# A decoder layer on one core: preparation joined to the attention block, stacked transfers regrouped, projection pairs split, ternary weights on another engine, another chunk order

**Profile.** One profiled execution on the slowest core, in us unless ns is written; L12 is line 12 of the kernel. 1 busy time (PEld: TensorE's weight loads), 2 busy tenths in 40 slices (PEclk: granted clock), 3 DMA queues, 4 the chain that ended last, 5 costly groups with the idle time before them and its releaser, 6 DMA issues. The chain is left out here.

```text
span 1117.5 us, 20747 instructions
## 1 busy us (share of the span) xinstructions
PE 951.5 (85%) x7237; PEld 657.5 (59%) x7237; DVE 822.0 (74%) x1470; ACT 594.6 (53%) x1677; POOL 447.5 (40%) x808
## 2 busy tenths in 40 slices
PE   0284889898989898976747799999999999999985
PEld 0263666767777676753424466666666666666653
DVE  7654998888888889897678977757566665657443
ACT  0333888888887878796635565232223332332221
POOL 0000223232322223232337754756657484756321
PEclk9987999999999999998679899999999999999988
DMA  9247543444343544346028864555355443554000
GB/s 365 74 110 219 149 116 102 141 105 144 98 132 92 139 111 127 112 130 163 21 65 238 212 182 111 123 142 123 104 123 128 123 124 92 122 122 119 10 20 20
DMA packets 83064, 138.38 MB, mean 124 GB/s; under 512 B 9776, under 2 KB 58992, under 8 KB 77584
## 3 DMA queue, kind: packets, MB, share of 16 engines
q1 hardware_dynamic: 82960, 137.06, 44.9%
HBM read 103.38 MB, written 16.86 MB: 108 GB/s over the span
## 5 line engine op out<-in xcount | busy, mean ns | idle before, releaser
L649 ACT ACTIVATE probs<-ps_s,neg_bias 128x256 f32<-128x256 f32 x512 | 236.1, 474 | 86.1 <-DVE neg_bias L821 85.5
L1112 PE MATMUL ps_c<-w_qkv,prod_hi 128*128 128x512 f16 (+3 forms) x1024 | 218.6, 303 | 22.2 <-DVE gated L1320 15.7
L1255 POOL TENSOR_TENSOR prod_lo<-prod,prod_hi 128x1024 f16<-128x1024 f32 x64 | 143.3, 2246 | 148.6 <-ACT prod_hi L1195 119.1
L813 DVE TENSOR_REDUCE row_max<-ps_s 128x4 f32<-128x1024 f32 x128 | 156.2, 1220 | 48.6 <-PE ps_s L463 47.9
L474 PE MATMUL ps_p<-x_halves,w_qkv 128*128 128x256 f16 x1344 | 160.1, 277 | 21.4 <-DVE qk L827 21.4
L1155 PE MATMUL ps_h<-y_hi,w_qkv 128*128 128x256 f16 x704 | 161.3, 276 | 1.4 <-DVE y_lo L1352 1.4
L1155 PE MATMUL ps_h<-y_lo,w_qkv 128*128 128x256 f16 x704 | 161.2, 275 | 0.0
L474 PEld LDWEIGHTS ps_p<-x_halves,w_qkv 128*128 128x128 f16 x1344 | 132.6, 99 | 41.7 <-DVE qk L827 24.2
L1112 PEld LDWEIGHTS ps_c<-w_qkv,prod_hi 128*128 128x128 f16 x1024 | 99.8, 99 | 87.5 <-issue 23.5
L1112 PE MATMUL ps_c<-w_qkv,prod_lo 128*128 128x512 f16 (+3 forms) x512 | 149.1, 304 | 0.0
L1363 DVE SCALAR_TENSOR_TENSOR g<-h,ffn_scal,ps_h 128x256 f32<-128x256 f32 x88 | 42.0, 477 | 132.0 <-ACT h L1222 132.0
(11 more groups left out here) (192 smaller groups left out, 1721.9 us busy)
## 6 DMA issues: line engine op xcount, KB each, us to landing
stack<-qk SPq DMA_DIRECT2D x384, 64.0 KB, 2.1
x_halves<-in_ctx_gate SPq DMA_DIRECT2D x16, 1024.0 KB, 9.3
xT<-in_ctx_gate SPq DMA_DIRECT2D x16, 1024.0 KB, 7.0
w_chunk<-in_wffn SPq DMA_DIRECT2D x8, 1056.0 KB, 6.2
w_chunk<-in_wffn SPq DMA_DIRECT2D x33, 256.0 KB, 5.2
toeplitz<-filt_halves_dram SPq DMA_DIRECT2D x8, 1024.0 KB
w_qkv<-toeplitz SPq DMA_DIRECT2D x32, 256.0 KB, 3.5
x_stage<-in_xT SPq DMA_DIRECT2D x4, 1024.0 KB, 9.0
```

The lines of the kernel that those rows point to most:

```text
L649: ins = act.activation(probs[:, slot % 4, w, s, :], ps_s[:, 2 * (slot % 2) + w, s, :], ACT.Exp, bias=neg_bias[:, slot % 2, w, s:s + 1], sc ...
L813: dve.tensor_reduce(row_max[:, hp], ps_s[:, 2 * hp:2 * hp + 2], AX, ALU.max).then_inc(max_done, 1)
L1112: ins = pe.matmul(ps_c[:, n % 2, mb * P:D], x[:, h % 2, cols].rearrange("p g i j -> p (g i j)"), toep[:, h % TOEP_SLOTS, half, 0:D - mb * ...
L1255: pool.tensor_tensor(prod_lo[:, h % 2, at], prod[:, h % 2, at], prod_hi[:, h % 2, at], ALU.subtract).then_inc(lo_ready, 1)
```

**Starting point.**

| | before |
|---|---|
| time, median of 3 runs | 1119.28 us (1118.06 to 1120.47) |
| the profiled execution, its own time | 1119.32 us |
| its span in the trace | 1117.5 us |
| PE busy | 951.5 us (85%) |
| VectorE (DVE) busy | 822.0 us (74%) |
| ScalarE (ACT) busy | 594.6 us (53%) |
| GpSimd (POOL) busy | 447.5 us (40%) |
| DMA | 138.38 MB, mean 124 GB/s |

**Task.**

```python
def _L0_attn_ref(x, q1_w, k1_w, q2_w, k2_w, v_w, o_w, lambda_param):
    q1, k1, q2, k2, v = (heads(x @ w.T) for w in (q1_w, k1_w, q2_w, k2_w, v_w))
    attn1 = softmax(q1 @ k1.T / sqrt(32))
    attn2 = softmax(q2 @ k2.T / sqrt(32))
    return merge((attn1 - lam * attn2) @ v) @ o_w.T

def ternary_quant(w):
    s = jnp.mean(jnp.abs(w))
    return jnp.clip(jnp.round(w / s), -1.0, 1.0) * s

x = _layernorm(x + _L0_attn_ref(x, ...))
x = _layernorm(x + _L0_xattn_ref(x, k, bias, ctx, ctx, 8))   # 32 filters, length 512, as Toeplitz products
x = _layernorm(x + _L0_ffn_ref(x, w1, w3, w2))               # silu(x w1q) * (x w3q), then w2q; hidden width 1365
```

**Modification.** The block `prepare` is gone; its loads, maxima and splits stand at the head of the attention block, and the maxima are reduced and turned into scales in three rounds (filters, lambda, x and the first two weights; the next two; the last two). The first batch's projections are ordered by pair kind, each waiting for its own weight halves; the loads of the next x, of the first feed-forward chunk and of the first context chunks are issued ahead of the stack's transfers, and the first Toeplitz transfer behind them. The weight columns are reordered on the host so that three transfers a block (12 a step) fill the stack in place of twelve (48 a step). A projection pair is made in two halves, the first at the end of an even slot, the second behind the scores of the odd slot; its two copies move by one slot. The feed-forward weights come three pieces to a transfer, with one triple prefetched in the attention block and two at the start of the third, and become ternary by two ScalarE operations (round by adding 1.5 x 2^23, then the sign), with none on VectorE. Of the last tile but one, six chunks are spread by 1.5 units and five stand behind the convolution; for the last tile one of the two halves is normalized by VectorE and the other by GpSimd. The Toeplitz tensor is stored with its two halves side by side.

```diff
-def prepare(nc, t, d):
-    with ExitStack() as ctx:
...
-            for i in range(6):
-                dve.wait_ge(w_loaded[i], 16)
-                ch.then(dve.tensor_reduce(part_max[:, CQ1 + i:CQ1 + i + 1], staged(i), AX, ALU.max, apply_absolute_value=True))
-            dve.nop().then_inc(max_ready, 1)
-            dve.wait_ge(all_max, 1)
...
-PIECE_SLOTS = 4
+PIECE_SLOTS = 3
...
+STACK_HALVES = (slice(0, 3, 2), slice(0, 4, 3), slice(1, 3))
+PHASES = (slice(CK, CK1 + 1), slice(CQ2, CK2 + 1), slice(CV, CO + 1))
...
-                        for j in range(PER_BLK):
-
-                            for row, halves in enumerate((slice(0, 3, 2), slice(0, 4, 3), slice(1, 3))):
-                                sp.dma_start(stack[HD * row:HD * row + HD, :, blk, j, :, :],
-                                             qk[HD * j:HD * j + HD, blk % 2, halves, :, :]).then_inc(stacked, 16)
+                        for row, halves in enumerate(STACK_HALVES):
+                            sp.dma_start(stack[HD * row:HD * row + HD, blk, :, :, :, :], qk[:, blk % 2, halves, :, :]).then_inc(stacked[blk], 16)
...
+            sp.dma_start(filt, d["filt"]).then_inc(filt_loaded, 16)
+            sp.dma_start(lam[:], d["lam"].rearrange("(o h) -> o h", o=1).broadcast_to([P, H])).then_inc(lam_loaded, 16)
+            for k in range(X_PIECES):
+                sp.dma_start(x_stage[:, x_piece(k)], d["xT"][:, x_piece(k)]).then_inc(x_loaded[k], 16)
+            for i in range(6):
+                sp.dma_start(staged(i), d["wproj"][:, i, :]).then_inc(w_loaded[i], 16)
+            sp.dma_start(xT[:, 1, :], d["xT"][:, KC * S:2 * KC * S]).then_inc(xT_loaded, 16)
+            sp.dma_start(w_chunk[:], d["wffn"][:, :, 0:CHUNK]).then_inc(chunk_loaded, 16)
+            for c in range(3):
+                load_ctx(c)
+            for p in range(PAIRS):
+                w, blk = p // NBLK, p % NBLK
+                sp.wait_ge(qk_lo, p + 1)
+                for row, halves in enumerate(STACK_HALVES):
+                    sp.dma_start(stack[HD * row:HD * row + HD, blk, :, :, w, :], qk[:, blk % 2, halves, w, :]).then_inc(stacked[blk], 16)
...
+            toeplitz(0)
             steps(sp, step, drain)
...
+            def project_half(n, at, p, i):
+
+                blk, w_at = p // 2, p % 2 * 2
+                if i == 0:
+                    wait(pe, qk_lo, n * PAIRS + p)
+                for c in range(KC):
+                    for k, (w, x) in enumerate(((w_hi, x_hi), (w_hi, x_lo), (w_lo, x_hi))):
+                        ins = pe.matmul(ps_p[:, i, :], w4(w, w_at + i)[:, c, blk * P:blk * P + P], x[:, at, c * S:c * S + S],
+                                        start=(c == 0 and k == 0), stop=(c == KC - 1 and k == 2))
+                if i == 1:
+                    ins.then_inc(qk_done, 1)
...
-                    if now["project"] and slot % 2 == 0:
-
-                        blk, w_at = slot // 4, slot % 4
-
-                        wait(pe, qk_lo, n * PAIRS + slot // 2 if now["attend"] else slot // 2 - 3)
-                        for i in range(2):
...
+                    if now["project"] and slot % 2 == 1:
+                        project_half(n, 1 - par, slot // 2, 1)
                     if now["project"] and slot == V_FIRST:
...
                         ins.then_inc(tr_done, 1)
+                    if now["project"] and slot % 2 == 0:
+                        project_half(n, 1 - par, slot // 2, 0)
...
+            pe.wait_ge(x_lo_ready, 2)
+            for p in range(PAIRS):
+                w_at, blk = p // NBLK * 2, p % NBLK
+                wait(pe, qk_lo, p - 3)
+                for i in range(2):
+                    pe.wait_ge(t["w_lo_ready"], w_at + i + 1)
...
+            weight_max(0)
+            weight_max(1)
+            dve.nop().then_inc(max_ready, 1)
+            weight_max(2)
+            scale_of(0)
+            weight_max(3)
+            dve.nop().then_inc(max_ready, 1)
...
+            weight_lo(dve, t, staged(0), 0)
+            weight_lo(dve, t, staged(1), 1)
+            scale_of(1)
...
         def chunk_slot(k, c):
 
-            return (k + 1) * TILE_UNITS + HID_AT + (c * HID_SLOTS // HC if k < TILES - 1 else c)
+            first = (k + 1) * TILE_UNITS + HID_AT
+            if k < TILES - 2:
+                return first + c * HID_SLOTS // HC
+            if k == TILES - 1:
+                return first + c
+            return first + (c * 3 // 2 if c < HC - LATE else TILE_UNITS - HID_AT + c - HC + LATE)
...
-            def load_piece(p):
-                wait(sp, ternary_done, p - PIECE_SLOTS + 1)
-                c, k = p // 3, p % 3
-                sp.dma_start(piece(p), d["wffn"][:, k, c * D:(c + 1) * D]).then_inc(piece_loaded[p % PIECE_SLOTS], 16)
+            def load_pieces(c):
+                wait(sp, ternary_done, 3 * (c - PIECE_SLOTS) + 3)
+                sp.dma_start(pieces(c), d["wpieces"][c]).then_inc(piece_loaded[c % PIECE_SLOTS], 16)
...
-                act.activation(sign[:], piece(p), ACT.Sign, bias=limit[:, 1, k:k + 1], scale=-1.0).then_inc(sign_done, 1)
-                act.wait_ge(sign_done, p + 1)
                 wait(act, ternary_done, p - 1)
-                act.activation(below[:, p % 2, :], sign[:], ACT.Relu).then_inc(below_done, 1)
+                act.activation(rounded[:, p % 2, :], pieces(c)[:, k * D:(k + 1) * D], ACT.Identity,
+                               bias=t["round_at"][:, 0:1], scale=inv_mean[:, k:k + 1]).then_inc(rounded_done, 1)
+
+            def ternary_of(p):
+
+                act.wait_ge(rounded_done, p + 1)
+                act.activation(ternary[:, p // 3, p % 3, :], rounded[:, p % 2, :], ACT.Sign, bias=t["round_at"][:, 1:2]).then_inc(ternary_done, 1)
...
-            def ternary_of(p):
-                c, k = p // 3, p % 3
-                dve.wait_ge(below_done, p + 1)
-                dve.scalar_tensor_tensor(out=ternary[:, c, k, :], in0=piece(p), scalar=limit[:, 0, k:k + 1],
-                                         in1=below[:, p % 2, :], op0=ALU.is_gt, op1=ALU.subtract).then_inc(ternary_done, 1)
...
+            def last_tile(k):
...
+                dve.wait_ge(moments3_done, 2 * k + 2)
+                root_column(Chain(dve, last_chain), dve, rstd[:, 1, 1:2], moments[:, 1, 1, 1:2], [x[:, 1, 1:2] for x in nt])
```

More of the change, by code:

```diff
@@ L44 @@
 G_SCALE = 2.0 ** -24
-CX, CQ1, CK1, CQ2, CK2, CV, CO, CK, CLAM = range(9)
+ROUND_AT = 1.5 * 2.0 ** 23
+CK, CLAM, CX, CQ1, CK1, CQ2, CK2, CV, CO = range(9)
 NMAX = 9
@@ L306, in attention @@
         y1 = sb("y1", [P, 2, SB, D], F32)
+        staged = lambda i: t["y1T"][:, 2 * i:2 * i + 2, :].rearrange("p q n -> p (q n)") if i < EARLY else t["late_stage"](i)
+        filt = x_rows[0:FILTERS].rearrange("p s n -> p (s n)")[:, 0:D + P]
+        filt_halves = mixed[0:FILTERS].rearrange("p a s n -> p (a s n)").bitcast(F16)[:, 0:2 * (D + P)].rearrange("p (a n) -> p a n", a=2)
+        lam = sb("lam", [P, H], F32)
+        part_max = sb("part_max", [P, NMAX], F32)
+        x_max = sb("x_max", [P, X_PIECES], F32)
+        maxima = sb("maxima", [P, NMAX], F32)
+        pow2 = sb("pow2", [P, NMAX], F32)
+        prep_tmp = sb("prep_tmp", [P, 4], F32)
+        w_loaded = [sem(f"w_loaded{i}") for i in range(6)]
+        x_loaded = [sem(f"x_all_loaded{k}") for k in range(X_PIECES)]
+        x_piece = lambda k: slice(k * (B * KC * S // X_PIECES), (k + 1) * (B * KC * S // X_PIECES))
+        filt_loaded, lam_loaded = sem("filt_loaded"), sem("lam_loaded")
+        max_ready, all_max, scaled, unscaled = sem("max_ready"), sem("all_max"), sem("scales_ready"), sem("unscales_ready")
+        prep_chain = sem("prep_chain")
+        filt_hi_ready, filt_lo_ready, filt_stored = sem("filt_hi_ready"), sem("filt_lo_ready"), sem("filt_stored")
+        ident_zero, ident_ready = sem("ident_zero"), sem("ident_ready")
         ps_s = ctx.enter_context(nc.psum_tensor("ps_s", [P, 4, SB, S], F32))
@@ L315, in attention @@
         x_hi_ready, x_lo_ready = t["x_hi_ready"], t["x_lo_ready"]
-        qk_done, qk_hi, qk_lo, stacked = sem("qk_done"), sem("qk_hi"), sem("qk_lo"), sem("stacked")
+        qk_done, qk_hi, qk_lo = sem("qk_done"), sem("qk_hi"), sem("qk_lo")
+        stacked = [sem(f"stacked{k}") for k in range(NBLK)]
         v_done, v_ready = sem("v_done"), sem("v_ready")
@@ L379, in first_loads @@
                 for h in range(TOEP_SLOTS):
-                    sp.dma_start(t["toep"][:, h], d["toeplitz"][h].rearrange("a p n -> p a n")).then_inc(t["toep_loaded"][h], 16)
-                sp.wait_ge(stacked, B * NBLK * COPIES * 16)
+                    sp.dma_start(t["toep"][:, h], d["toeplitz"][h]).then_inc(t["toep_loaded"][h], 16)
+                for blk in range(NBLK):
+                    sp.wait_ge(stacked[blk], stack_count(B - 1))
                 for h in range(2):
@@ L387, in first_loads, with step @@
                 sp.wait_ge(chunk_summed, B * 3)
-                for p in range(PIECE_SLOTS):
```

(147 more changed lines are left out.)

257 lines of the change are left out of this document (100 added, 157 removed).

**Effect.** The edit cost 3.0% of the run time.

The kernel after the change takes 1152.85 us (median of 4 runs, 1148.77 to 1157.07), against 1118.67 us for the kernel before: a ratio of 1.0303, 95% interval 1.0257 to 1.0349. It is slower by 34 us, where 82 us less had been forecast. The profiled execution took 1148.77 us, its span is 1146.9 us, 29.4 us longer than the span before (1117.5 us).

The account below looks back on a forecast made before the run. The prediction gave four stages four limits: VectorE's early work before the first head, TensorE in attention, VectorE before the first hidden chunk, the last norm's gap. 1119 - 35 - 18 - 16 - 13 = 1037 us, range 1008 to 1066 us.

Parts of the forecast that it names:

- Attention was to gain 18 us: Attention heads: a 1.4 us projection half fills TensorE's wait before the v product; 0.14 us a head, 128 heads, 18 us.
- The way to a slower kernel: Odd attention slots: the half delays the next scores by 1.4 us, 64 times, 90 us; near 1145 us; chance of slower 0.03.
- The start was to save 35 us: Before the first head: scales in rounds and loads ahead of the Toeplitz transfer bring it from 98 to 63 us.
- The stage up to the first hidden matmul was to save 16 us: Roughly 75 us up to the first hidden chunk: less ternary work on VectorE and longer weight rows save about 16 us.
- The end was to save 13 us: Around the last norm: five chunks in TensorE's gap save about 10 us, the norm on two engines another 3 us.
- five chunks in the gap: At 1064 to 1078 us, TensorE busy 10 of 14 us: chunks of the tile before fill it, about 10 us.
- the last norm on two engines: At the kernel's end: sharing the last norm between two engines saves another 3 us.
- the four terms: Savings over the whole kernel: start 35, attention 18, stage up to the first hidden chunk 16, end 13 us.

**Why the prediction was wrong.**

The main cause of the measured 1152.85 us is the projection pair made in two halves at new places, with its low copy one slot later: it made attention 73.0 us longer (4.13 us a head in place of 3.55), while the other parts of the change saved 29.7, 6.9 and 6.9 us. With the pairs whole and their copies at the old places, and all else as changed, the kernel took 1081.02 us, 71.8 us less. With the split alone added to the kernel before, it took 1194.29 us, 75 us more.

Within that loss two mechanisms were separated:

- The late low copy. The next pair's first half writes the buffer that VectorE's low copy reads. VectorE now makes that copy behind the row maxima of the same even slot, so TensorE stands still, and the next scores stand behind it in order; VectorE then waits for those scores. With TensorE let go by ScalarE's copy instead, the kernel took 1107.97 us: 44.9 of the 71.8 us. With whole pairs and only the copy late, it took 1247.79 us.
- The place of the projection. Before, 2.78 us of projection stood between the even slot's scores and the transposes, while ScalarE finished the copy of an earlier transposed head. Behind the transposes it covers nothing. Moving a whole pair there, and nothing else, took the kernel from 1081.02 to 1131.94 us. With halves at their new places and the wait on the low copy gone, 1107.97 - 1081.02 = 27.0 us are left; there TensorE waits 56.8 us ahead of the transposes, where whole pairs have 9.7. How much of the 27.0 us is the place of the first half and how much the second half in the odd slots was not separated.

The windows view of the whole attention stage, from the second row maximum to the last, of the kernel after and of the kernel with whole pairs (us; busy time of PE, PEld, DVE, ACT and POOL; granted clock, DMA share, GB/s):

```profile
70.40:590.90 520.50, 415.84 (x3272) 294.13 (x3270) 386.68 (x831) 370.39 (x1293) 133.32 (x411) 0.96 0.55 109
73.31:521.70 448.39, 396.13 (x3266) 296.87 (x3265) 396.44 (x830) 368.18 (x1288) 125.24 (x410) 0.97 0.64 126
```

The same for all kernels, in us, with TensorE's three main waits in the stage:

| | stage | granted clock | TensorE busy | TensorE idle | wait for the low copy | ahead of transposes | ahead of the product with v |
|---|---|---|---|---|---|---|---|
| before | 447.5 | 0.97 | 393.7 | 53.9 | 21.4 | 9.4 | 27.7 |
| after | 520.5 | 0.96 | 415.8 | 104.7 | 56.3 | 40.6 | 2.7 |
| pairs whole again | 448.4 | 0.97 | 396.1 | 52.3 | 10.5 | 9.7 | 26.4 |
| halves, let go by the high copy | 481.7 | 0.94 | 415.9 | 65.8 | 0.0 | 56.8 | 2.7 |
| whole pair behind transposes | 499.1 | 0.95 | 410.3 | 88.8 | 0.0 | 80.7 | 3.2 |
| whole pairs, low copy late | 618.9 | 0.87 | 464.7 | 154.2 | 132.4 | 9.1 | 7.7 |

(One wait of 13.3 us among the 21.4 of before lies mostly ahead of the stage; the fourth row is from an execution of 1113.26 us, the slowest of four.) Against whole pairs the change lengthens attention by 72.1 us. Of these, TensorE is idle for 52.4: it waits 45.8 us more for the low copy and 30.9 more ahead of the transposes, and 23.7 less ahead of the product with v. The other 19.7 us are a longer busy time for the same work. Halving itself does not explain them: from its start to the start of the matmul right behind it a half takes 1.32 us and a whole pair 2.62 us. The granted clock was 0.96 in place of 0.97; what else makes them up was not settled.

The Trainium skill, "Perfetto Trace Analysis", section "Matmuls", advises that independent matmul groups rotate through different banks of PSUM, the memory that TensorE's products land in, so that their evacuation overlaps the next group. All pairs here share one buffer, and the runs agree as far as its release goes: letting the next half start earlier gave 44.9 us. A second buffer was not tried. The Trainium skill, "PSUM — Partial Sum Buffer", section "Engine vs sequencer instructions", says that matmuls start and complete in program order; the trace agrees: the scores that need no copy came at 215.47 us, behind the half that had waited until 214.16.

The points of the prediction, one by one:

- Attention was to gain 18 us because a half of 1.4 us would stand ahead of TensorE's wait before the product with v, and TensorE would remain the limit. This is the step that failed. The half does fill that wait: 11.8 us in 206 fell to 0.0. But the prediction left out what lets the half start and what the moved work had covered before. The new waits, 24.9 us for the low copy and 12.7 us ahead of the transposes in the same stretch, are three times the one that went, so TensorE did not remain the limit: over attention its idle time rose from 53.9 to 104.7 us, and the stage lost 73.0 us where 18 were to be won.
- The way to a slower kernel was named, with 1145 us, close to the measured 1152.85, but by another mechanism, the half's own length in the odd slots, 64 times (the trace has 56 pairs beside heads); the closeness is luck. With the halves left in the odd slots and the wait on the low copy gone, the kernel was at 1107.97 us, below the 1118.67 us of before; the length of the half is not the main cause.
- The start was to save 35 us, from a first head near 98 us to one near 63. The second head's row maximum came at 70.40 us in place of 100.06, which saved 29.7. The mechanism was right, though the first head had come at 81.1 us before, and what ended near 98 us was VectorE's wait of 16.45 us for the context.
- The stage up to the first hidden matmul was to save 16 us and saved 6.9. The windows view of this stage, before and after:

```profile
575.79:647.10 71.31, 56.42 (x342) 30.39 (x343) 62.65 (x67) 41.91 (x61) 51.20 (x39) 0.90 0.78 201
619.05:683.40 64.35, 53.24 (x342) 29.25 (x343) 38.43 (x45) 43.67 (x60) 47.04 (x39) 0.95 0.78 217
```

  VectorE was relieved, 38.43 us busy in place of 62.65. But the term was larger than what there was to win: TensorE's idle time was 14.9 us before, and 11.1 us of it are left; the other 3.2 us saved are the same 342 matmuls, at a granted clock of 0.95 in place of 0.90. TensorE waited 14.7 us for VectorE's gated products before and 7.3 after, and 3.5 us for GpSimd are new. One wait that is left goes back to the order of the loads. In the chain of waits after, ScalarE's ternary operations release the sync queue, in which the gate rows (what VectorE multiplies the convolution with) stand behind the weight pieces, and VectorE then waits for that transfer and TensorE for VectorE:

```profile
626.13 0.81 ACT rounded L1276
626.94 0.62 ACT w_qkv L1282
...
629.10 0.33 SPq L1139
...
631.92 12.94 DMA x_halves<-in_ctx_gate
...
644.94 0.70 DVE gated L1400
```

  This transfer of 12.94 us stands where a weight transfer of 9.38 us stood in the chain before; VectorE's wait for it is 2.87 us and TensorE's behind that 3.12 us. Whether another order of the queue would give the rest was not tried.
- The end was to save 13 us: 10 by five chunks in the gap, 3 by the last norm on two engines. The whole stretch from the first hidden matmul on saved 6.9. From the last product's end to the span's end it is 1146.9 - 1135.03 = 11.9 us, in place of 1117.5 - 1104.22 = 13.3, so the norm gave 1.4 us. The other 5.5 us lie between the first hidden matmul and the last product's end. The gap there was filled, but there were not 10 us in it. From the first hidden matmul to the last product's end, before and after:

```profile
647.10:1104.22 457.12, 451.12 (x3309) 297.51 (x3306) 287.27 (x469) 149.16 (x276) 261.15 (x329) 0.99 0.42 106
683.40:1135.03 451.63, 448.65 (x3309) 295.90 (x3307) 279.30 (x457) 150.23 (x277) 259.67 (x329) 1.00 0.43 109
```

  TensorE's idle time fell from 6.0 to 3.0 us, and the same 3309 matmuls took 2.5 us less, at a granted clock of 1.00 in place of 0.99. In the gap itself 4.0 of 14 us were idle, and 32 hidden matmuls took 6.60 us there, where 16 take 1.75 us after the gap (clock 1.00); together that is about 4.0 + 3.1 = 7 us to win, an estimate from these numbers.

The errors of the four terms, 5.3 + 91.0 + 9.1 + 6.1 = 111.5 us, are four fifths attention.

**What to carry to other kernels.**

Before work is moved into an engine's wait, follow two things: what lets the moved work start at its new place, and which wait it was covering at the old one. On an engine that works in order, a wait for a buffer holds back everything behind it; if what stands behind it feeds the engine that must free the buffer, the two engines take turns instead of overlapping. A split is best taken in one step at a time: here a change with 38 us of gains in it (1081.02 us with whole pairs, against 1119.07 us for the kernel before on the same chip) was measured as a loss of 34 us because of one part.

**What the runs showed that was not expected.**

- TensorE's clock fell where it had to wait longest: with whole pairs and a late low copy the granted clock was 0.88 from 200 to 406 us (1.00 in the kernel before), and one pair took 4.46 us after a wait of 2.41 us, where a pair takes 2.78 us at 1.00.
- Regrouping the stack's transfers from 48 of 64 KB a step to 12 of 256 KB raised the time to landing from 2.1 to 5.8 us and changed the pace of the heads by nothing that shows: 3.55 and 3.56 us with whole pairs, 4.15 and 4.13 us with halves. The transfers before and after (size of one, median us to landing):

```profile
stack<-qk SPq DMA_DIRECT2D x384, 64.0 KB, 2.1
stack<-qk SPq DMA_DIRECT2D x84, 256.0 KB, 5.8
```

- Halving a pair cost TensorE nothing that shows. The listed durations, 1.48 us for twelve matmuls and 2.78 us for twenty-four, overlap with what follows. From its start to the start of the matmul behind it a half takes 215.47 - 214.16 = 1.31 us in one round of the kernel after, and a pair takes 2.62 us, as here with whole pairs:

```profile
206.79 2.78 PE L370 MATMUL ps_p<-x_halves,w_qkv 128*128 128x256 f16 x24
209.41 0.60 PE L466 MATMUL ps_t<-ident,mixed 128*128 128x128 f32 x4
```
